# Causal attention in a two-layer block: masks of the score maxima in 64-row tiles, values of a chunk in one piece behind the maxima, first operands loaded a phase earlier

## The chip, the cores and the metric

The kernel is one launch on one core of one Trainium2 chip. The metric is device time in microseconds (us). The kernel before was timed three times: median 1604.92, from 1586.52 to 1610.77. All rows below are from one further, profiled execution of 1601.74 us, whose recorded span is 1600.1 us; the clock granted to TensorE over it was 0.815 of full speed on average.

## What is computed

Two layers, each an attention-like part and a mixture of experts, with modulated layer norms in front. The change touches only the first part of layer 0, causal attention over 4 batches of 1024 tokens, 16 heads of 8 channels:

```python
qkv = x @ W_attn + b_attn
q, k, v = jnp.split(qkv, 3, axis=-1)
q, k, v = (split_heads(q), split_heads(k), split_heads(v))   # 16 heads of D = 8
q = apply_p_rope(q, positions, D)
k = apply_p_rope(k, positions, D)
attn = jnp.einsum('bhqd,bhkd->bhqk', q, k) / jnp.sqrt(D)
attn = jnp.where(causal_mask, attn, jnp.finfo(attn.dtype).min)
attn = jax.nn.softmax(attn, axis=-1)
y = jnp.einsum('bhqk,bhkd->bhqd', attn, v)
return y @ W_proj + b_proj
```

The state-space part of layer 1, both mixtures of experts and their routing are the same text in both kernels.

## The kernel before

The program is a row of phases (`setup_phase`, `qkv_phase`, `attention_phase`, `project_phase` and the later ones). Each phase is a block: all engines meet at its end, and its semaphores are cleared by SyncE (SP).

**Projection (`qkv_phase`).** Eight steps of 512 tokens. In each, q and k are rotated and split into three bf16 terms whose sum is the f32 value; SP stores each term to `d.qk` in DRAM (three stores a step, L390). ScalarE's `high` (L352) for step s + 2 waits until the stores of step s have landed, since they leave from the same buffer.

**Attention (`attention_phase`).** The work comes in 16 quads, t = 0 to 15: one batch, four heads. A quad's operands sit in `qk[t % 4]`: 48 rows (six products of terms by 8 channels) for the heads x = 0, 1 at partitions 0 to 63 (s = 0), and the same for two more heads at partitions 64 to 127 (s = 1). Matmuls on them use half of the array each (`tile_position=(64 * s, 0)`, "row tiles" from here on), and the two halves run at the same time. SP loads a quad by 12 DMAs (L592): quads 0 and 1 at the phase's start, then eight small ones (L610) that fill two rows of ones in each buffer, then quads 2 and 3, and later quad t + 4 once quad t is done.

For each quad TensorE does three kinds of work, in one queue:

- **Maxima.** `s_item` (L644) computes the scores of 128 queries against up to 512 keys into one of two PSUM buffers `sps`, and VectorE reduces them to row maxima (L770). 20 such items make a quad. Where the piece touches the diagonal, two more matmuls (L648), 128 rows of an identity (`identb`) by 128 columns of a mask (`maskb`), one for each s, add -1e30 above it. 16 places of a quad have such a pair. When the 20 are done, the maxima are transposed (L655), split into two bf16 rows (L778, L780) and put by SP into rows 48 and 49 of the quad's operand (L602, `max_to_rows`).
- **Scores.** `scores(t, m)` (L683) computes the scores again, transposed, with the maxima and the rows of ones as 49th and 50th row, so that they come out with the maximum subtracted. 10 chunks (`CHUNKS`) of four heads ("units") make 27 items m of one or two units, which go by turns to the PSUM buffers `tpb` (one unit) and `tpa` (two). ScalarE exponentiates each item (L745) into `prob`; GpSimd clears diagonal blocks (L573).
- **Values.** `values` (L704) multiplies a chunk's `prob` by v, four heads side by side in 32-column tiles (`tile_position=(0, 32 * h)`), in f32, all 128 rows of the array. The sums are copied by ScalarE (L734), transposed by TensorE (L661, `o_item`) and divided on VectorE (L784, L788).

The order is written out: `_ring` puts the maxima of quad t + 1, the transposes and the outputs behind items of quad t by `place_of`. TensorE does, for each m: `scores(t, m)`, then the values that are due, then `ring(RING[t, m])`. The first quad's maxima and four items of the second one's come ahead of everything (`BEFORE`). Values of a chunk whose last score item is `LAST[c]` come in pieces of at most 256 columns: the first piece three items behind it, the others four; chunks 0 and 3, which open an output half, in one piece four items behind. `_ring` and `place_of` are the same text in both kernels.

Of the kernel before, what the change touches and what calls it, by code (L numbers as in the profile page):

```python
# [8 lines left out]
BF16 = mybir.dt.bfloat16  # L9
# [5 lines left out]
P = 128  # L15
# [95 lines left out]
def setup_phase(nc, w, d, m):  # L111
    with ExitStack() as ctx:
# [19 lines left out]
        with nc.Block() as block:  # L132
            @block.sync
            def _(sp):
                for l in range(2):
                    with nc.allow_non_contiguous_dma(reason="4 conditioning rows as columns"):
                        sp.dma_start(csT[:, l, :], d.c[l].rearrange("b f -> f b")).then_inc(c_in, 16)
                    sp.dma_start(wm[:, l, :], d.wmod[l]).then_inc(c_in, 16)
                sp.dma_start(w.x[:], d.x.rearrange("b (n p) c -> p (b n) c", p=P)).then_inc(x_in, 16)
                sp.dma_start(w.wqkv[:], d.w_attn).then_inc(attn_in, 16)  # L140
                sp.dma_start(brow[:], d.b_attn[0:2 * C].rearrange("(j c) -> j c", j=2)).then_inc(attn_in, 16)
                sp.dma_start(w.ident[:], d.ident).then_inc(attn_in, 16)
                sp.dma_start(w.bv[:], d.b_attn[2 * C:].rearrange("(o c) -> o c", o=1).to_broadcast([P, C])).then_inc(cst_in, 16)
# [12 lines left out]
                sp.wait_ge(cst_in, 16 * 11)  # L156
# [99 lines left out]
def qkv_phase(nc, w, d):  # L256
    with ExitStack() as ctx:
# [17 lines left out]
        with nc.Block() as block:  # L275
# [108 lines left out]
            def _(sp):  # L384
# [6 lines left out]
                staged(sp, NS, (0, store))  # L391
# [20 lines left out]
HALF_END = [2, 9]  # L412
WIDTH = [sum(p[2] for p in parts) for half, parts in CHUNKS]
# [63 lines left out]
def pieces_of(c):  # L477

    if c in (0, HALF_END[0] + 1):
        return [], CHUNKS[c][1]  # L480
    out = []
    for j, q0, n, col in CHUNKS[c][1]:
        for a in range(0, n, 256):
            out.append((j, q0 + a, min(256, n - a), col + a))
    return out[:1], out[1:]


def attention_phase(nc, w, d):
    with ExitStack() as ctx:
# [4 lines left out]
        qk = [sb(f"qk{b}", [P, 2, 2, T], BF16) for b in range(4)]  # L494
# [15 lines left out]
        max_hi, bias_gated, ones_in = sem("max_hi"), sem("bias_gated"), sem("ones_in")  # L510
        qk_in = [sem(f"qk_in{b}") for b in range(4)]
        m_in = [sem(f"m_in{b}") for b in range(4)]
        LOADED, ROWS = 12 * 16, 4 * 16
        PAIR = 2 * T
# [24 lines left out]
        with nc.Block() as block:  # L539
# [41 lines left out]
            def _(sp):  # L581
                def load(t):

                    b, quad, buf = t // NQ, t % NQ, qk[t % 4]
                    row = 0
                    for n, rows in enumerate((3, 2, 1)):
                        for side, term, step in ((0, n, 0), (1, 0, C * T)):
                            for s in range(2):
                                at = b * (3 * C * T) + quad * (HD * HQ * T) + (side * NB * 3 + term) * (C * T) + s * PAIR
                                src = bass.AP(d.qk.tensor, at, [[step, rows], [HQ * T, HD], [1, PAIR]])  # L590
                                lo = 64 * s + row * HD
                                sp.dma_start(buf[lo:lo + rows * HD, side].rearrange("p x t -> p (x t)"),  # L592
                                             src).then_inc(qk_in[t % 4], 16)
                        row += rows

# [9 lines left out]
                load(0)  # L605
                load(1)
                for b in range(4):
                    for s in range(2):
                        src = bass.AP(d.onesb.tensor, d.onesb.offset, [[PAIR, 2], [1, PAIR]])
                        sp.dma_start(qk[b][64 * s + KR:64 * s + KR + 2, 1].rearrange("p x t -> p (x t)"), src).then_inc(ones_in, 16)  # L610
                load(2)
                load(3)
                max_to_rows(0)
                for t in range(NQUAD):
                    if t + 1 < NQUAD:
                        max_to_rows(t + 1)
                    if t + 4 < NQUAD:

                        sp.wait_ge(t_ready, NTI * (t + 1))
                        load(t + 4)  # L620

            @block.tensor
            def _(pe):
# [11 lines left out]
                def s_item(t, n):  # L635
# [5 lines left out]
                    for at, x in enumerate(heads):  # L641
# [46 lines left out]
                def values(t, c, second):  # L688
                    half = CHUNKS[c][0]
                    if not second or not pieces_of(c)[0]:  # L690
                        if DIAGS[c]:
                            pe.wait_ge(masked, masks_until(t, c))
                        else:
                            pe.wait_ge(exp_done, exps_until(t, c))
                        if c == 0:
                            pe.wait_ge(v_copied, t + 1)
                        if c == 0 or c == HALF_END[0] + 1:

                            after(pe, o_out, 2 * t + half)
                    for j, q0, n, col in pieces_of(c)[second]:  # L700
                        o0 = q0 - half * ST
                        for u, (s, x) in enumerate(UNITS):
                            h = 2 * s + x
                            ins = nc.tensor.matmul(ops[32 * h:32 * h + 32, o0:o0 + n], vs[t % 2][:, j, h, :],  # L704
                                                   prob[:, PBUF[c] * HQ + u, col:col + n], start=c in (0, HALF_END[0] + 1),
                                                   stop=c in HALF_END, skip_group_check=True, tile_position=(0, 32 * h))
                    if second:
                        ins.then_inc(pv_done, 1)
# [12 lines left out]
                for t in range(NQUAD):  # L721
# [1394 lines left out]
def program(nc, d):  # L2116
# [12 lines left out]
    with ExitStack() as ctx:  # L2129
# [6 lines left out]
        w.identb, w.trib, w.onesb = (sb(n, [P, P], BF16) for n in ("identb", "trib", "onesb"))  # L2136
# [9 lines left out]
        w.maskb = sb("maskb", [P, P], BF16)  # L2146
# [11 lines left out]
        m.cols = sb("cols", [P, 6, NG])  # L2158
        with ExitStack() as first:
# [8 lines left out]
        attention_phase(nc, w, d)  # L2168
        project_phase(nc, w, d)
# [74 lines left out]
```

## Time and profile before

| | before |
|---|---|
| median of 3 runs (lowest, highest), us | 1604.92 (1586.52, 1610.77) |
| profiled execution, us (span) | 1601.74 (1600.1) |
| TensorE matmul / VectorE / ScalarE / GpSimd busy, share of span | 69% / 58% / 38% / 29% |
| row maxima L770, VectorE busy, us | 345.7 |
| exponentials L745, ScalarE busy, us | 193.1 + 127.9 |
| values L704, TensorE busy, us | 189.8 |
| score matmuls for the maxima L644, us | 143.8 |
| mask matmuls L648, us | 76.8 |
| scores L683, us | 85.9 + 80.6 |

Busy time of the matmuls of one line is the time in which at least one of them runs; matmuls overlap in the array, so that what an operation takes of TensorE is read from the distance between the starts of neighbours, not from its duration. Times in the rows are us from the span's start.

### The profile page before, as it was taken

Reading aid. Unit: us, or ns where it says so; the run is one execution under the profiler, and the core shown is the slowest. Engines: PE = TensorE matmul, PEld = TensorE weight load, DVE = VectorE, ACT = ScalarE, POOL = GpSimd, SP = SyncE. Lnnn points to the kernel's source line nnn. Section 1 sums busy time; section 2 is a strip of 40 time slices with the busy share of each in tenths; the row PEclk is TensorE's granted clock in tenths of the full one; section 3 lists DMA queues with packets and bytes.
Section 4 is the critical chain, followed back from the end, with each engine's and each line's share of the span. In section 5 each row is a group of like instructions: output and inputs, shape, how many; then the busy total and the mean of one; then the engine's idle time right before and its main releaser. Section 6 shows DMA issues by size and latency. Waiting matters only on the chain. (4 is left out here: it accounts for less than half of the span.)

```text
span 1600.1 us, 23683 instructions
## 1 busy us (share of the span) xinstructions
PE 1100.6 (69%) x8245; PEld 649.5 (41%) x8245; DVE 931.4 (58%) x1977; ACT 613.5 (38%) x1186; POOL 456.5 (29%) x482
## 2 busy tenths in 40 slices
PE   5570699999999999855985994054366530399990
PEld 5330123333333333245554884044353520177770
DVE  6582757777777777188223443898835820044444
ACT  1351146666666666723332552121012120144440
POOL 2133012112112112100773554118000157334440
PEclk8775569999999999975896997577687555599995
DMA  4622100001001000002111232202081131112215
GB/s 129 271 93 83 38 7 34 23 22 39 23 23 39 23 22 2 2 1 62 55 50 49 81 83 66 78 0 107 4 257 60 40 103 50 38 56 57 57 50 166
DMA packets 106868, 97.66 MB, mean 61 GB/s; under 512 B 15585, under 2 KB 94580, under 8 KB 106372
## 3 DMA queue, kind: packets, MB, share of 16 engines
q1 hardware_dynamic: 76932, 67.69, 13.8%
q0 software_dynamic: 8704, 17.97, 3.4%
q10 hardware_dynamic: 21120, 10.49, 2.3%
q8 instruction: 72, 1.18, 0.3%
q14 instruction: 40, 0.33, 0.1%
HBM read 53.37 MB, written 38.26 MB: 57 GB/s over the span
## 5 line engine op out<-in xcount | busy, mean ns | idle before, releaser
L770 DVE TENSOR_REDUCE part<-sps 128x2 f32<-128x1024 f32 (+2 forms) x320 | 345.7, 1115 | 139.4 <-PE sps L648 94.6
L745 ACT ACTIVATE prob<-tpa 128x1024 f32<-128x1024 f32 (+1 forms) x208 | 193.1, 928 | 105.3 <-PE tpa L683 105.1
L1408 DVE TENSOR_TENSOR ehid<-esg,epg 128x176 f32<-128x176 f32 (+1 forms) x144 | 61.8, 429 | 258.8 <-ACT esg L1389 256.6
L573 POOL TENSOR_SCALAR_AFFINE_SELECT prob<-prob 128x512 f32<-128x512 f32 x128 | 80.0, 637 | 444.4 <-ACT prob L745 444.4
L1375 POOL DMA_INDIRECT yk<-yo,place x144 | 143.9, 999 | 189.1 <-ACT yo L1397 188.5
L704 PE MATMUL ops<-prob,vs 128*32 128x256 f32 (+2 forms) x2304 | 189.8, 403 | 1.0 <-POOL prob L573 1.0
L644 PE MATMUL sps<-qk 48*128 48x512 bf16 (+3 forms) x768 | 143.8, 355 | 62.8 <-DMA qk<-in_onesb 39.8
L745 ACT ACTIVATE prob<-tpb 128x512 f32<-128x512 f32 (+1 forms) x224 | 127.9, 571 | 113.6 <-PE tpb L683 111.1
L1455 PE MATMUL epg<-up,xT 128*128 x576 | 161.6, 404 | 4.7 <-issue 1.7
L1293 POOL DMA_INDIRECT xg<-h,slot x128 | 123.9, 968 | 38.9 <-issue 37.8
L1445 PE MATMUL epT<-ident,xt 128*128 128x128 f32 x144 | 41.4, 287 | 121.1 <-DMA xt<-xg 111.8
L1474 PE MATMUL epd<-down,ehidT 128*128 (+1 forms) x720 | 106.3, 278 | 3.1 <-ACT yo L1397 2.0
L1455 PEld LDWEIGHTS epg<-up,xT 128*128 128x128 f32 x576 | 95.4, 196 | 28.1 <-issue 11.1
L644 PEld LDWEIGHTS sps<-qk 48*128 48x128 bf16 x768 | 38.3, 95 | 154.1 <-DVE part L770 69.8
L1474 PEld LDWEIGHTS epd<-down,ehidT 128*128 128x128 f32 (+1 forms) x720 | 91.8, 191 | 7.0 <-issue 6.5
L1389 ACT ACTIVATE esg<-epg 128x176 f32<-128x176 f32 (+1 forms) x144 | 56.3, 391 | 89.4 <-PE epg L1455 88.9
L683 PE MATMUL tpb<-qk 50*128 50x512 bf16 (+3 forms) x256 | 85.9, 356 | 6.4 <-DMA qk<-mrow 3.4
L1385 ACT COPY xT<-epT 128x128 f32<-128x128 f32 x144 | 37.3, 259 | 119.4 <-PE epT L1445 118.8
L683 PE MATMUL tpa<-qk 50*128 50x512 bf16 (+3 forms) x512 | 80.6, 333 | 1.1 <-ACT prob L745 0.5
L1397 ACT ACTIVATE yo<-epd,xt 128x128 f32<-128x128 f32 x144 | 52.9, 368 | 70.8 <-PE epd L1474 70.8
L648 PE MATMUL sps<-maskb,identb 128*128 128x128 bf16 x512 | 76.8, 235 | 0.0
L704 PEld LDWEIGHTS ops<-prob,vs 128*32 128x32 f32 x2304 | 46.1, 109 | 69.0 <-issue 58.0
(311 smaller groups left out, 1717.7 us busy)
## 6 DMA issues: line engine op xcount, KB each, us to landing
xg<-empty SPq DMA_DIRECT2D x2, 4680.0 KB, 18.2
xt<-xg SPq DMA_DIRECT2D x144, 65.0 KB, 1.8
gat<-yk ACTq DMA_DIRECT2D x32, 256.0 KB, 4.3
tz<-kpad SPq DMA_DIRECT2D x8, 1024.0 KB, 7.7
qk<-term SPq DMA_DIRECT2D x24, 256.0 KB, 2.1
qk<-qk SPq DMA_DIRECT2D x64, 96.0 KB
wr<-powr SPq DMA_DIRECT2D x8, 516.0 KB, 3.6
qk<-qk SPq DMA_DIRECT2D x64, 64.0 KB
```

Of the source, the lines that this page charges most:

```text
L573: nc.gpsimd.affine_select(out=blk, in_=blk, pattern=[[0, HQ], [1, P]], compare_op=ALU.is_ge, fill=0.0, base=0, channel_multiplier=-1).then ...
L644: ins = nc.tensor.matmul(out[:, s, at * wd:(at + 1) * wd], qk[t % 4][lo:lo + KR, 0, x, i * P:(i + 1) * P], qk[t % 4][lo:lo + KR, 1, x, c0: ...
L648: ins = nc.tensor.matmul(out[:, s, (at + 1) * wd - P:(at + 1) * wd], w.identb[:], w.maskb[:], start=False, stop=True, skip_group_check=True)
L683: ins = nc.tensor.matmul(slot_of(t, m)[:, bank, col:col + n], qk[t % 4][lo:lo + KR + 2, 1, x, j * P:(j + 1) * P], qk[t % 4][lo:lo + KR + 2 ...
L704: ins = nc.tensor.matmul(ops[32 * h:32 * h + 32, o0:o0 + n], vs[t % 2][:, j, h, :], prob[:, PBUF[c] * HQ + u, col:col + n], start=c in (0, ...
L745: nc.scalar.activation(prob[:, at:at + len(units), 0:n], slot_of(t, m)[:, :, 0:n], ACT.Exp, scale=float(HD) ** -0.5).then_inc(exp_done, 1)
L770: freed(nc.vector.tensor_reduce(to, src, AX.X, ALU.max, negate=True))
L1293: nc.gpsimd.indirect_dma_start(out=d.xg[layer], out_offset=bass.IndirectOffsetOnAxis(ap=w.slot[k][:, t:t + 1], axis=0), in_=w.h[:, t, :], ...
L1375: nc.gpsimd.indirect_dma_start(out=d.yk, out_offset=bass.IndirectOffsetOnAxis(ap=place[:, u:u + 1], axis=0), in_=yo[u][:], in_offset=None) ...
L1408: nc.vector.tensor_tensor(hid[u % 4][:], sg[u % 2][:], u_of(u % 2), ALU.mult).then_inc(hid_done, 1)
L1455: ins = nc.tensor.matmul((g_of, u_of)[k](u % 2), xT[u][:], rhs, start=True, stop=True)
L1474: ins = nc.tensor.matmul(pd[:, 0:C], hidT[u % 2][0:cw, m, :], wt[0:cw, m, :], start=m == 0, stop=m == M - 1)
```

## The change

In four parts; L numbers of the kernel after are given in brackets.

1. **Masks.** `identb` and `maskb` are replaced by `half`, which holds rows 0 to 63 (u = 0) and rows 64 to 127 (u = 1) of both, once on partitions 0 to 63 and once on 64 to 127. A mask is now two pairs of matmuls in the row tiles of the scores: one pair of 64 rows by 128 columns, one of 64 rows by 64 columns (L648).
2. **Values.** `pieces_of` is gone. A chunk's values go in one piece for each of its parts (L704), three items behind its last score item (chunks 0 and 3: four, as before).
3. **Order within an item.** The maxima of the ring come before the values.
4. **Loads.** The four `qk` buffers and their semaphores live from before the projection. The rows of ones are loaded at the start of the projection, and quads 0 to 3 (all of batch 0) in its steps 2 to 5, 12 DMAs behind the stores of each step. TensorE waits for the rows of ones behind `BEFORE`, no longer ahead of it.

```diff
@@ setup_phase @@
-                sp.dma_start(w.identb[:], d.identb).then_inc(cst_in, 16)
-                sp.dma_start(w.maskb[:], d.maskb).then_inc(cst_in, 16)
+                for n, src in enumerate((d.identb, d.maskb)):
+                    for lo in (0, 64):
+                        sp.dma_start(w.half[lo:lo + 64, n], src.rearrange("(u r) k -> r u k", u=2)).then_inc(cst_in, 16)
@@ qkv_phase @@
-                staged(sp, NS, (0, store))
+                for b in range(4):
+                    for s in range(2):
+                        src = bass.AP(d.onesb.tensor, d.onesb.offset, [[PAIR, 2], [1, PAIR]])
+                        sp.dma_start(w.qk[b][64 * s + KR:64 * s + KR + 2, 1].rearrange("p x t -> p (x t)"), src).then_inc(w.ones_in, 16)
+
+                def first_loads(b, u):
+
+                    if b == 1 and u == 0:
+                        for half in range(2):
+                            sp.wait_ge(stored[half], 16 * 3)
+                    if b > 0 and 2 * b + u < 6:
+                        load_quad(sp, w, d, 2 * b + u - 2)
+                staged(sp, NS, (0, store), (0, first_loads))
@@ attention_phase, SyncE @@
-                load(0)
-                load(1)
-                for b in range(4):
-                    for s in range(2):
-                        src = bass.AP(d.onesb.tensor, d.onesb.offset, [[PAIR, 2], [1, PAIR]])
-                        sp.dma_start(qk[b][64 * s + KR:64 * s + KR + 2, 1].rearrange("p x t -> p (x t)"), src).then_inc(ones_in, 16)
-                load(2)
-                load(3)
                 max_to_rows(0)
@@ attention_phase, TensorE @@
-                        for s in range(2 * diag):
-                            ins = nc.tensor.matmul(out[:, s, (at + 1) * wd - P:(at + 1) * wd], w.identb[:], w.maskb[:],
-                                                   start=False, stop=True, skip_group_check=True)
+                        for u in range(2 * diag):
+
+                            for s in range(2):
+                                lo = 64 * s
+                                ins = nc.tensor.matmul(out[:, s, (at + 1) * wd - P + 64 * u:(at + 1) * wd], w.half[lo:lo + 64, 0, u, :],
+                                                       w.half[lo:lo + 64, 1, u, 64 * u:], start=False, stop=u == 1,
+                                                       skip_group_check=True, tile_position=(lo, 0))
...
-                    for j, q0, n, col in pieces_of(c)[second]:
+                    for j, q0, n, col in parts:
...
                 def after_item(t, m):
-                    for back, second in ((4, 1), (3, 0)):
-                        tt, mm = (t, m - back) if m >= back else (t - 1, m - back + NTI)
-                        if 0 <= tt < NQUAD and mm in LAST:
-                            c = LAST.index(mm)
-                            if pieces_of(c)[second]:
-                                values(tt, c, second)
                     ring(RING[t, m])
-
-                pe.wait_ge(ones_in, 8 * 16)
+                    for c in range(NCH):
+                        at = NTI * t + m - LAST[c] - (4 if c in OPENING else 3)
+                        if at % NTI == 0 and 0 <= at // NTI < NQUAD:
+                            values(at // NTI, c)
+
                 ring(BEFORE)
+                pe.wait_ge(w.ones_in, 8 * 16)
```

**How the order moves, TensorE.** These are rows of TensorE's program in one quad of the steady loop, from item m = 8 to item 10; `sps`, `tpa`, `tpb` are the PSUM buffers named above, `ops` the sums of the values. Before:

```order
L683 MATMUL tpb<-qk 128x512
L704 MATMUL ops<-prob,vs 32x256 x4
L644 MATMUL sps<-qk 128x512 x2
L683 MATMUL tpa<-qk 128x512 x2
L704 MATMUL ops<-prob,vs 32x128 x4
L644 MATMUL sps<-qk 128x384 x2
L648 MATMUL sps<-maskb,identb 128x128 x2
L683 MATMUL tpb<-qk 128x512
L704 MATMUL ops<-prob,vs 32x256 x4
```

And in the changed kernel, the same three items of the same quad:

```order
L684 MATMUL tpb<-qk 128x512
L641 MATMUL sps<-qk 128x512 x2
L704 MATMUL ops<-prob,vs 32x384 x4
L684 MATMUL tpa<-qk 128x512 x2
L641 MATMUL sps<-qk 128x384 x2
L648 MATMUL sps<-half 128x128 x2
L648 MATMUL sps<-half 128x64 x2
L684 MATMUL tpb<-qk 128x512
L704 MATMUL ops<-prob,vs 32x256 x4
L704 MATMUL ops<-prob,vs 32x128 x4
```

Chunk 1's values (256 and 128 columns in two visits) have become one piece of 384 columns behind the maxima of item 8, item 9 has no values any more, and chunk 2's two parts stand behind one another in item 10. A mask is four matmuls in two pairs instead of one pair.

**How the order moves, SyncE.** The end of the projection and the start of attention on SP's queue, where `qk<-term_0` to `term_2` are the stores of a step's three terms, `qk<-qk` the loads of a quad and `qk<-mrow` the rows of maxima. Before:

```order
L390 DMA qk<-term_2 128x2x512
L275 UNCONDITIONAL_BRANCH
L257 ISA x16
L2159 ISA
L580 UNCONDITIONAL_BRANCH
L592 DMA qk<-qk 24x1x2048 x4
L592 DMA qk<-qk 16x1x2048 x4
L592 DMA qk<-qk 8x2048 x4
```

And in the changed kernel, from a step of the projection on:

```order
L391 DMA qk<-term_0 128x2x512
L391 DMA qk<-term_1 128x2x512
L391 DMA qk<-term_2 128x2x512
L504 DMA qk<-qk 24x1x2048 x4
L504 DMA qk<-qk 16x1x2048 x4
L504 DMA qk<-qk 8x2048 x4
L391 DMA qk<-term_0 128x2x512
...
L276 UNCONDITIONAL_BRANCH
L258 ISA x16
L2160 ISA
L599 UNCONDITIONAL_BRANCH
L607 DMA qk<-mrow 1x16x128 x8
```

The 48 loads of the first four quads, which stood behind the block's start, now stand between the stores of steps 2 to 5; the first thing on SP in attention is the rows of maxima.

## Rows read from the trace of the kernel before

**Rows 1.** Busy time by stretch; columns are named in the first line.

```profile
core 0: us, PE busy (x) PEld busy (x) DVE busy (x) ACT busy (x) POOL busy (x), PEclk, DMA share, GB/s
134.00:150.00 16.00, 0.00 (x0) 0.00 (x0) 0.00 (x0) 1.28 (x1) 13.33 (x13) 0.50 0.19 64
150.00:162.00 12.00, 0.00 (x0) 0.00 (x0) 0.00 (x0) 0.00 (x0) 0.00 (x0) 0.50 0.20 74
162.00:175.00 13.00, 10.11 (x52) 3.03 (x52) 10.86 (x11) 0.00 (x0) 0.00 (x0) 0.50 0.18 70
175.00:192.70 17.70, 10.17 (x50) 2.92 (x49) 13.81 (x16) 0.00 (x0) 0.00 (x0) 0.50 0.06 24
226.60:243.60 17.00, 17.00 (x111) 4.24 (x112) 7.56 (x8) 7.92 (x11) 3.14 (x5) 0.50 0.09 28
269.30:627.90 358.60, 344.11 (x3372) 121.89 (x3373) 278.68 (x325) 241.84 (x348) 64.12 (x109) 1.00 0.08 26
627.90:654.40 26.50, 24.89 (x247) 8.48 (x248) 17.06 (x21) 19.87 (x29) 5.36 (x10) 1.00 0.01 2
654.40:680.80 26.40, 22.05 (x228) 7.40 (x228) 1.65 (x6) 20.20 (x30) 5.58 (x9) 1.00 0.01 2
```

**Rows 2.** Timeline around the start of attention: start, us, engine, line; idle before.

```profile
134.56 1.84 POOL L543 MEMSET vs<- 128x1024 f32 x2 [9.51 <-POOLq L275]
...
135.54 14.32 SPq L592 DMA_DIRECT2D qk<-qk  x24
...
149.90 2.33 SPq L610 DMA_DIRECT2D qk<-in_onesb  x8
...
162.13 0.29 PE L644 MATMUL sps<-qk 48*128 48x128 bf16 x2 [39.78 <-DMA qk<-in_onesb]
...
192.71 0.61 PE L683 MATMUL tpb<-qk 50*128 50x512 bf16 x1 [3.37 <-DMA qk<-mrow]
...
236.82 0.63 PE L683 MATMUL tpb<-qk 50*128 50x512 bf16 x1
```

**Rows 3.** Timeline of SP's queue, two steps of the projection.

```profile
101.09 8.88 SPq L390 DMA_DIRECT2D qk<-term  x4
109.61 8.87 SPq L390 DMA_DIRECT2D qk<-term  x4
```

**Rows 4.** Timeline of TensorE's matmuls in the steady loop.

```profile
403.49 1.07 PE L704 MATMUL ops<-prob,vs 128*32 128x512 f32 x8
404.49 0.39 PE L683 MATMUL tpa<-qk 50*128 50x512 bf16 x2
...
405.82 0.39 PE L683 MATMUL tpb<-qk 50*128 50x512 bf16 x1
406.14 0.64 PE L704 MATMUL ops<-prob,vs 128*32 128x256 f32 x8
406.71 0.39 PE L644 MATMUL sps<-qk 48*128 48x512 bf16 x2
407.03 0.28 PE L648 MATMUL sps<-maskb,identb 128*128 128x128 bf16 x2
407.25 0.39 PE L683 MATMUL tpa<-qk 50*128 50x512 bf16 x2
...
414.52 0.34 PE L683 MATMUL tpa<-qk 50*128 50x256 bf16 x4
414.69 0.38 PE L644 MATMUL sps<-qk 48*128 48x512 bf16 x2
...
422.42 0.39 PE L644 MATMUL sps<-qk 48*128 48x512 bf16 x2
422.65 0.32 PE L683 MATMUL tpb<-qk 50*128 50x384 bf16 x1
```

**Rows 5.** Waits between engines from 240 to 640 us: total, times, longest.

```profile
PE sps L644 <- DVE part L770: 14.6, 27, 0.8
```

**Rows 6.** Timeline of ScalarE, items m = 11 and 12 of a quad.

```profile
401.11 1.02 ACT L745 ACTIVATE prob<-tpa 128x1024 f32<-128x1024 f32 x1 [0.36 <-PE tpa L683]
402.03 0.58 ACT L734 COPY osb<-ops 128x512 f32<-128x512 f32 x1
402.50 0.62 ACT L745 ACTIVATE prob<-tpb 128x512 f32<-128x512 f32 x1
```

More of the change, by code:

```diff
@@ L474, with load_quad @@
         MAX_AT[_it[1]] = _n
[L477 to L485, printed above, removed]
+PAIR = 2 * T
+def load_quad(sp, w, d, t):
+    b, quad, buf = t // NQ, t % NQ, w.qk[t % 4]
+    row = 0
+    for n, rows in enumerate((3, 2, 1)):
+        for side, term, step in ((0, n, 0), (1, 0, C * T)):
+            for s in range(2):
+                at = b * (3 * C * T) + quad * (HD * HQ * T) + (side * NB * 3 + term) * (C * T) + s * PAIR
+                src = bass.AP(d.qk.tensor, at, [[step, rows], [HQ * T, HD], [1, PAIR]])
+                lo = 64 * s + row * HD
+                sp.dma_start(buf[lo:lo + rows * HD, side].rearrange("p x t -> p (x t)"), src).then_inc(w.qk_in[t % 4], 16)
+        row += rows
 def attention_phase(nc, w, d):
@@ L492, in attention_phase @@
         sem = lambda n: semaphore_of(nc, ctx, n)
-        qk = [sb(f"qk{b}", [P, 2, 2, T], BF16) for b in range(4)]
+        qk = w.qk
         vs = [sb(f"vs{p}", [P, TPB, HQ, 32]) for p in range(2)]
@@ L509, in attention_phase @@
                                                      sem("rec_done"), sem("zeroed"))
-        max_hi, bias_gated, ones_in = sem("max_hi"), sem("bias_gated"), sem("ones_in")
-        qk_in = [sem(f"qk_in{b}") for b in range(4)]
+        max_hi, bias_gated = sem("max_hi"), sem("bias_gated")
+        qk_in = w.qk_in
         m_in = [sem(f"m_in{b}") for b in range(4)]
         LOADED, ROWS = 12 * 16, 4 * 16
-        PAIR = 2 * T
         diags_before = [sum(DIAGS[:c]) for c in range(NCH + 1)]
@@ L581, in _ @@
             def _(sp):
[L582 to L587, printed above, removed]
-                            for s in range(2):
[L589 to L594, printed above, removed]
                 def max_to_rows(t):
@@ L619, in _ @@
                         sp.wait_ge(t_ready, NTI * (t + 1))
-                        load(t + 4)
+                        load_quad(sp, w, d, t + 4)
             @block.tensor
@@ L646, in s_item @@
                                                    skip_group_check=True, tile_position=(lo, 0))
-                        for s in range(2 * diag):
-                            ins = nc.tensor.matmul(out[:, s, (at + 1) * wd - P:(at + 1) * wd], w.identb[:], w.maskb[:],
-                                                   start=False, stop=True, skip_group_check=True)
+                        for u in range(2 * diag):
+                            for s in range(2):
+                                lo = 64 * s
+                                ins = nc.tensor.matmul(out[:, s, (at + 1) * wd - P + 64 * u:(at + 1) * wd], w.half[lo:lo + 64, 0, u, :],
+                                                       w.half[lo:lo + 64, 1, u, 64 * u:], start=False, stop=u == 1,
+                                                       skip_group_check=True, tile_position=(lo, 0))
                     filled(ins)
@@ L686, in scores, with values @@
                     ins.then_inc(t_ready, 1)
[L688 to L699, printed above, removed]
-                    for j, q0, n, col in pieces_of(c)[second]:
+                def values(t, c):
+                    half, parts = CHUNKS[c]
+                    if DIAGS[c]:
+                        pe.wait_ge(masked, masks_until(t, c))
+                    else:
+                        pe.wait_ge(exp_done, exps_until(t, c))
+                    if c == 0:
+                        pe.wait_ge(v_copied, t + 1)
+                    if c in OPENING:
+                        after(pe, o_out, 2 * t + half)
+                    for j, q0, n, col in parts:
                         o0 = q0 - half * ST
@@ L2135, in program @@
         w.ident, w.flip = sb("ident", [P, P]), sb("flip", [P, P])
-        w.identb, w.trib, w.onesb = (sb(n, [P, P], BF16) for n in ("identb", "trib", "onesb"))
+        w.trib, w.onesb = (sb(n, [P, P], BF16) for n in ("trib", "onesb"))
         w.iota, w.octal = sb("iota", [P, P + 1]), sb("octal", [P, UN])
@@ L2145, in program @@
         w.wo, w.bo = sb("wo", [P, C]), sb("bo", [P, C])
-        w.maskb = sb("maskb", [P, P], BF16)
+        w.half = sb("half", [P, 2, 2, P], BF16)
         w.scattered = [[ctx.enter_context(nc.semaphore(f"scattered{k}_{layer}")) for k in range(2)] for layer in range(2)]
@@ L2158, in program @@
         m.cols = sb("cols", [P, 6, NG])
+        operands = ExitStack()
+        w.qk = [operands.enter_context(nc.sbuf_tensor(f"qk{b}", [P, 2, 2, T], BF16)) for b in range(4)]
+        w.qk_in = [semaphore_of(nc, operands, f"qk_in{b}") for b in range(4)]
+        w.ones_in = semaphore_of(nc, operands, "ones_in")
         with ExitStack() as first:
@@ L2168, in program @@
         attention_phase(nc, w, d)
+        operands.close()
         project_phase(nc, w, d)
```

9 lines of the change are left out of this document (4 added, 5 removed).

## The prediction, made before the changed kernel was run

> **What bounds the kernel now.** I read the busy time by stretch first, since the whole-program shares mix phases with different limits. In the 12 quads from 269.3 to 627.9 us [rows 1] TensorE is busy 344.11 of 358.60 us (96%), VectorE 278.68 (78%), ScalarE 241.84 (67%). Per quad that is a period of 29.88 us, with 28.68 of TensorE, 23.22 of VectorE and 20.15 of ScalarE. The list of waits from 240 to 640 us agrees: what TensorE waits for is VectorE's reduction, 14.6 us in 400 [rows 5], about 1.1 us a quad. So the loop is TensorE's, with VectorE 6.7 us behind it. The reader should take both numbers: the first says that work taken off TensorE shortens the loop, the second how far.
>
> The second thing is a hole. Attention begins at 134.56 us (GpSimd's first work), SP issues 24 loads in 14.32 us, then the ones, and TensorE's first matmul starts at 162.13, released by the rows of ones [rows 2]. In 134 to 162 us TensorE and VectorE do nothing at all, and from 162 to 192.7 us, the first quad's maxima, VectorE is busy 24.67 of 30.7 us while TensorE's clock is at 0.50, which is 1.2 GHz [rows 1]. There VectorE sets the pace.
>
> **Masks.** Read starts, not durations [rows 4]. A pair of score matmuls of 512 columns takes 0.23 us when more row-tile work follows (422.42 to 422.65), but 0.32 us when the full-array mask follows (406.71 to 407.03); the mask pair then takes 0.22 us (407.03 to 407.25). So a mask costs 0.22 + 0.09 = 0.31 us. The new one stays in the row tiles: 128 and then 64 columns in both halves at once. Nearest row: four matmuls on `tpa`, 256 and 128 columns in each half, take 0.17 us (414.52 to 414.69), each with its weight load, so 0.057 us per 128 columns. By columns alone 192 of them cost 0.085 us. I take 0.11 us, two times the 128-column share, because a 64-column matmul may be too short to hide the next weight load; the upper bound is 0.22 us, the present pair. Saved: 0.20 us a place, 16 places a quad, 3.2 us (between 1.4, if the new mask costs 0.22, and 3.6).
>
> The Trainium skill, "TensorE: Matmul & The Clock Gate", section "LDWEIGHTS (loading the stationary operand)", speaks against this part: a weight load takes its columns divided by 1.2 GHz however few rows it has, 107 ns for 128 columns, and halving the rows doubles the loads. By that figure two loads per half cost 0.21 us and the saving per place is 0.10 us. The trace leans the other way: in the 0.17 us above each half loaded 128 columns of weights twice.
>
> **Values.** 256 columns take 0.57 us (406.14 to 406.71), 512 take 1.00 (403.49 to 404.49) [rows 4], so a visit has a fixed cost of 2 x 0.57 - 1.00 = 0.14 us, and it makes the row-tile work ahead of it drain too: 0.32 us for 512 score columns (405.82 to 406.14) instead of 0.23. Together 0.23 us. Visits per quad fall from 18 to 10: six chunks that came in two pieces come in one, and chunks 2 and 8 have their two parts in one visit. Saved: 8 x 0.23 = 1.8 us.
>
> **What that leaves in the loop.** TensorE's work per quad becomes 28.68 - 3.2 - 1.8 = 23.7 us, beside 23.2 of VectorE. They are level, and TensorE works strictly in order with two `sps` buffers and two score buffers, so waits must grow. Two sources:
>
> - ScalarE. Values now come in lumps, 10 items of 27 have them, and between lumps TensorE runs out of score buffers. Items 11 to 13 are the worst place: TensorE has about 1.4 us of work in them, ScalarE an exponential of 1.02, an output copy of 0.58 and an exponential of 0.62 [rows 6]. Item 13 needs the buffer of item 11, item 14 that of item 12. Followed that costs 1.0 us; items 3 to 5, with the other output copy, 0.7 us. Sum 1.7.
> - VectorE. The maxima stand ahead of the values, so a wait for `sps` now delays the values and scores behind it. Today's 1.1 us a quad [rows 5] cannot fall much when VectorE has 23.2 us to do; part of it coincides with the ScalarE waits. I take 1.0.
>
> Period: 23.7 + 1.7 + 1.0 = 26.4 us, 3.5 less. Floor: VectorE's 23.2 + today's 1.1 = 24.3. Top: the mask at 0.22 us (+1.8) gives 28.2.
>
> **The loads.** With the operands in place TensorE starts at about 134.6 instead of 162.13: 27.5 us. What hides them: a projection step is 109.61 - 101.09 = 8.52 us long and SP issues three stores in it [rows 3], the first two steps in question looking alike. A load takes 14.32 / 24 = 0.60 us of SP [rows 2], so 12 loads take 7.2 us. They stand behind a step's last store, so the next step's first store is about 5 us late, the second about 1, the third on time; the only one who waits for them is ScalarE, two steps (over 8 us) later. Cost nothing. If a load took 0.3 us more, each of four steps would grow by up to 2.5 us, +10 in all. The rows of ones and quads 1 to 3 are wanted only later. GpSimd's first 13 us of work [rows 1] now lies beside the first reductions; nobody waits for it before the first masked chunk. In setup two more DMA issues on SP stand ahead of later loads: +1.
>
> **The sum**, stage by stage, against the profiled execution's 1601.74 us:
>
> - start of attention: -27.5
> - first maxima, 162.13 to the first scores at 192.71 [rows 2]: VectorE's pace, 24.67 us busy and about 3.4 us of waiting for the maxima's rows. Half of the remaining idle time goes: -1.5
> - quad 0 (192.71 to 236.82, its first score matmul to the next quad's [rows 2]), nearly all at the low clock: drains are as long as before and columns twice, so the saving is about the same: -5. Quad 1 (to 269.3): -4
> - quads 2 to 13: 12 x 3.5 = -42
> - quad 14 (26.50 us [rows 1]) has 8 mask places: 1.6 + 1.8, less a wait of 0.9: -2.5
> - quad 15 to the end of attention (26.40 us [rows 1]) has no maxima. TensorE is busy 22.05 and ScalarE 20.20; values fall by 1.8, but the lumps starve ScalarE between items: -0.5
> - setup: +1
>
> Sum -82, so 1601.7 - 82 = 1519.7, **1520 us**. The profiled execution lies 3 us below the median of the runs shown, within their spread of 24.
>
> **The rivals.**
>
> 1. *The loop meets VectorE's floor.* Waits on ScalarE coincide with those on VectorE: 24.3 us a quad, 12 x 2.1 = 25 less: 1495. For it: VectorE has maxima in its buffers during each lump. Against: the two output copies.
> 2. *TensorE saves less or waits more.* The mask costs 0.22 us, or lumps leave 2 us more of waits: 28.2 us a quad, 12 x 1.8 = 22 more: 1542.
> 3. *Loads lengthen the projection.* SP is full (7.2 + 3 x 0.36 of 8.52 us): +10, 1530. Against: slack of a step.
> 4. *The loop is unmoved* and only the start is gained: 1601.7 - 27.5 - 1.5 + 1 = 1574. For it: nothing but that VectorE and ScalarE might interlock with TensorE in order; against: 96% busy.
> 5. *The other side: the clock.* With TensorE at about 90% busy instead of 96, its clock could fall to 0.50 in the steady loop. Quad 0 at the low clock would take about 39 us, 12.5 more than 26.4. From seven such quads on (82 / 12.5) the kernel is not faster, with ten it is 2.7% slower; with all 14 it is 1694 us. For it: from 226.60 to 243.60 us the clock is 0.50 although TensorE is busy all 17.00 us [rows 1]. Against: in quads 14 and 15 TensorE is busy 24.89 of 26.50 and 22.05 of 26.40 us, 84% in the last, at 1.00 throughout.
>
> The Trainium skill's page "TensorE: Matmul & The Clock Gate", section "What's actually happening", has activity release the throttle and idleness bring it back. The 28 idle us at 0.50 agree; the 17.00 busy us at 0.50 do not, which is why rival 5 keeps a chance.
>
> **How the numbers follow.** The forecast's own case (25.5 to 27.4 us a quad, loads hidden) has 0.50, its own range 1509 to 1532. Rival 1 has 0.15, rival 2 0.20, rival 3 0.08, rival 4 0.03, rival 5 0.04. The length of the low-clock stretch at the start may move by 15 us, about 7 us of time. The range reaches over rivals 1 and 2: 1492 to 1546. Two per cent, about what a measurement of this kernel tells from no change, is 32 us, so faster needs less than 1573. Only rivals 4 and 5 can miss that: faster 0.93, same 0.04, slower 0.03.
>
> **What would show it.** Right: the first score matmul within a few us of attention's first GpSimd work; stores of the projection at most 6 us late and its end unmoved; mask pairs about 0.05 us apart, the score pair ahead of them without its 0.09; 18 visits become 10; a period of 26.4 us with waits of TensorE for ScalarE around the two output copies. Wrong: a period under 25 or over 27.5 us, ACT's `high` waiting for stores, or a granted clock of 0.50 after the second quad.

## The result, and the profile after

| | before | after |
|---|---|---|
| median, us (10 runs each) | 1608.65 | 1544.21 |
| lowest to highest | 1586.52 to 1613.86 | 1535.88 to 1553.64 |
| profiled execution's span | 1600.1 | 1537.3 |

The ratio is 0.965, 95% interval 0.960 to 0.970. The change is faster, as forecast, but by 3.5% where the forecast was 5.3%. 1520 was forecast, with a range of 1492 to 1546. The median lies 24 us above the forecast; the kernel before also came out slower here than the 1604.92 us shown ahead of the prediction, and the ratio on those 1604.92 us gives 1548.6, just above the range. Several terms of the sum missed, in both directions, so the stages come first. Ratios are of fast runs alone, and beside e11 and e12 five runs of the kernel before at 1611 to 1613 us count as slow; with them these two ratios would be about 0.5% lower.

Busy time by stretch of the changed kernel, columns as in [rows 1]: the stretch in which attention used to begin, the start of the first maxima, the first quad at either clock, quads 2 to 13, quad 14, and the last quad to its last transposes.

```profile
134.00:150.00 16.00, 0.00 (x0) 0.00 (x0) 2.45 (x2) 2.09 (x2) 0.00 (x0) 0.50 0.38 136
150.00:162.00 12.00, 8.32 (x80) 3.84 (x80) 11.01 (x11) 1.28 (x1) 11.77 (x13) 0.50 0.01 1
178.40:190.30 11.90, 11.15 (x79) 4.46 (x83) 9.09 (x9) 6.12 (x9) 2.50 (x5) 0.50 0.01 1
190.30:210.60 20.30, 17.07 (x200) 6.81 (x194) 17.91 (x21) 13.28 (x19) 2.30 (x5) 1.00 0.01 2
237.90:565.80 327.90, 290.29 (x3180) 116.17 (x3181) 276.98 (x325) 234.86 (x348) 63.85 (x109) 1.00 0.08 28
565.80:591.80 26.00, 22.22 (x215) 7.76 (x215) 16.10 (x21) 19.43 (x29) 5.29 (x10) 1.00 0.01 1
591.80:622.20 30.40, 24.30 (x164) 6.40 (x164) 1.10 (x4) 19.95 (x30) 5.58 (x9) 0.83 0.01 1
```

| stage | before, us | after, us | change | forecast |
|---|---|---|---|---|
| to attention's first work | 134.6 | 150.0 | +15.4 | +1 (setup) |
| from there to the first scores | 58.1 | 28.4 | -29.7 | -29 |
| quad 0 / quad 1 | 44.1 / 32.5 | 32.1 / 27.3 | -12.0 / -5.2 | -5 / -4 |
| quads 2 to 13 | 358.6 | 327.9 | -30.7 | -42 |
| quad 14 | 26.5 | 26.0 | -0.5 | -2.5 |
| quad 15 to the last transposes | 25.5 | 30.1 | +4.6 | -0.5 |
| the rest of the program | 920.2 | 915.4 | -4.8 | 0 |

The first line is the largest miss. SP's queue in the timeline of the changed kernel, steps 2 to 7 of the projection (L504 are the loads, L391 the stores):

```profile
91.60 7.20 SPq L504 DMA_DIRECT2D qk<-qk  x12
98.85 1.44 SPq L391 DMA_DIRECT2D qk<-term  x3
100.33 7.84 SPq L504 DMA_DIRECT2D qk<-qk  x12
108.21 3.76 SPq L391 DMA_DIRECT2D qk<-term  x3
112.02 9.09 SPq L504 DMA_DIRECT2D qk<-qk  x12
121.15 3.29 SPq L391 DMA_DIRECT2D qk<-term  x3
124.47 9.81 SPq L504 DMA_DIRECT2D qk<-qk  x12
134.33 8.67 SPq L391 DMA_DIRECT2D qk<-term  x6
```

```profile
109.80 2.18 SPq L391 DMA_DIRECT2D qk<-term  x1
```

The first load takes the 7.2 us that I had read, the fourth 9.81, and three stores grow from 1.44 to over 3 us. The row by itself is one of them: 2.18 us for one issue. So the issuing itself is held up. The stores also land late: the trace has the third store of a step landing 11.7 and 12.0 us after its issue began (109.80 to 121.52, 122.29 to 134.30), where it took 2.1 us before the first load. ScalarE then stands where I said nobody would; its row among the waits from 110 to 151 us:

```profile
ACT term L353 <- DMA qk<-term: 15.8, 2, 8.5
```

That is two waits of 7.3 and 8.5 us for stores of two steps earlier, 15.8 us together against 15.4 lost. The prediction had named this, "ACT's `high` waiting for stores", as a sign that it was wrong.

What a mask costs now, and what a chunk in two parts, is in the timeline of TensorE's steady loop:

```profile
438.14 0.39 PE L684 MATMUL tpa<-qk 50*128 50x512 bf16 x2
438.36 0.33 PE L641 MATMUL sps<-qk 48*128 48x384 bf16 x2
438.53 0.25 PE L648 MATMUL sps<-half 64*128 64x128 bf16 x4
438.62 0.38 PE L684 MATMUL tpb<-qk 50*128 50x512 bf16 x1
438.92 0.86 PE L704 MATMUL ops<-prob,vs 128*32 128x256 f32 x16
439.71 0.39 PE L684 MATMUL tpa<-qk 50*128 50x512 bf16 x2
```

From start to start: 0.17 us for 384 score columns, with nothing added ahead of the masks, then 0.09 us for all four mask matmuls. In each half that is 192 columns at the rate of those 384. I had taken 0.11. And the waits around the output copy, a little later in the same timeline:

```profile
441.28 0.39 PE L684 MATMUL tpa<-qk 50*128 50x512 bf16 x2 [0.50 <-ACT prob L742]
...
442.26 0.39 PE L684 MATMUL tpb<-qk 50*128 50x512 bf16 x1 [0.37 <-ACT prob L742]
```

### The profile page after: what moved, and what is told of

Same layout as the page of the kernel before. It is cut to its first block and busy times, and to the rows that moved or that the text cites. A ratio compares the mean times of both kernels' runs of the same rounds, so it can differ in the third digit from the quotient of the medians.

```text
span 1537.3 us, 23174 instructions
## 1 busy us (share of the span) xinstructions
PE 1006.2 (65%) x7989; PEld 632.9 (41%) x7989; DVE 928.2 (60%) x1977; ACT 603.6 (39%) x1186; POOL 454.9 (30%) x482
## 5 line engine op out<-in xcount | busy, mean ns | idle before, releaser
L641 PE MATMUL sps<-qk 48*128 48x512 bf16 (+3 forms) x768 | 145.0, 344 | 60.8 <-PEq L276 32.1
L704 PE MATMUL ops<-prob,vs 128*32 128x512 f32 (+3 forms) x1536 | 160.6, 506 | 1.5 <-POOL prob L592 1.5
L641 PEld LDWEIGHTS sps<-qk 48*128 48x128 bf16 x768 | 48.6, 96 | 98.6 <-DVE part L767 53.0
L684 PEld LDWEIGHTS tpa<-qk 50*128 50x128 bf16 x512 | 25.1, 94 | 123.7 <-ACT prob L742 96.2
L1442 PEld LDWEIGHTS epT<-ident,xt 128*128 128x128 f32 x144 | 20.8, 145 | 131.0 <-DMA xt<-xg 119.2
```

The lines of the kernel that those rows point to most:

```text
L641: ins = nc.tensor.matmul(out[:, s, at * wd:(at + 1) * wd], qk[t % 4][lo:lo + KR, 0, x, i * P:(i + 1) * P], qk[t % 4][lo:lo + KR, 1, x, c0: ...
L684: ins = nc.tensor.matmul(slot_of(t, m)[:, bank, col:col + n], qk[t % 4][lo:lo + KR + 2, 1, x, j * P:(j + 1) * P], qk[t % 4][lo:lo + KR + 2 ...
L1442: nc.tensor.transpose(pT[:, 0:P], xt[u][:, 0:C], w.ident[:]).then_inc(in_ps, 1)
```

## The experiments

Ratios are to the kernel before on the same chip; "first work" is GpSimd's first in attention, and the stages are of one profiled execution each. "Period" is the mean over quads 2 to 13.

| run | median, us | ratio (interval) | first work | period | last quad |
|---|---|---|---|---|---|
| changed kernel | 1544.21 | 0.965 (0.960 to 0.970) | 150.0 | 27.33 | 30.1 |
| e1 masks only | 1544.2 | 0.959 (0.955 to 0.963) | 132.7 | 26.86 | 25.5 |
| e2 values only | 1590.98 | 0.988 (0.984 to 0.991) | 134.2 | 29.70 | 32.7 |
| e3 loads only | 1579.48 | 0.984 (0.979 to 0.989) | 149.9 | 29.88 | 25.5 |
| e4 loads spread | 1531.22 | 0.951 (0.947 to 0.954) | 136.9 | 27.32 | 32.7 |
| e5 pieces, maxima first | 1537.69 | 0.959 (0.950 to 0.968) | 150.2 | 27.10 | 27.0 |
| e6 one piece, values first | 1529.28 | 0.953 (0.943 to 0.962) | 149.8 | 26.31 | 33.0 |
| e7 masks, four spread loads | 1526.42 | 0.951 (0.942 to 0.960) | 138.2 | 26.86 | 27.0 |
| e8 masks, two loads | 1521.69 | 0.950 (0.940 to 0.959) | 136.0 | 26.86 | 25.5 |
| e9 changed, quad 15 in pieces | 1552.16 | 0.970 (0.963 to 0.976) | 151.6 | 27.33 | 27.2 |
| e10 combined | 1517.93 | 0.948 (0.943 to 0.953) | 134.2 | 26.31 | 35.1 |
| e11 combined, quads 14, 15 in pieces | 1511.71 | 0.947 (0.941 to 0.953) | 133.5 | 26.31 | 25.5 |
| e12 changed, quads 14, 15 in pieces | 1543.2 | 0.965 (0.958 to 0.973) | 151.4 | 27.33 | 25.5 |

**One part at a time.** Three kernels are the one before with one part of the change each.

> The kernel before with the new masks alone (half-array pairs of 128 and 64 columns). Values, order and loads as before. Theory: a mask now costs about 0.09 us on TensorE instead of 0.31, so TensorE's work per steady quad falls by about 3.5 us from 28.7 and the period from 29.88 to 26.5 to 27.0 us, VectorE (23.2 us) being next; attention still starts its first matmul near 162 us. In all about 45 us less, ratio 0.972. Rival: the loop's gain needs the values in one piece as well; then the period stays above 28.5 us and the ratio above 0.985.

```diff
-                        for s in range(2 * diag):
+                        for u in range(2 * diag):
...
+                            for s in range(2):
...
```

The period is 26.86 us, in the expected band. The total fell by more than expected (0.959 for 0.972), since quads 0 and 1 also shrank, from 44.1 and 32.5 us to 32.0 and 26.9, with the clock up 11 us after the first scores instead of 24. The masks alone are as fast as the whole change.

> The kernel before with the values in one piece and the maxima ahead of them; masks and loads as before. Theory: eight visits fewer take 1.8 us off TensorE's 28.7 per quad, but lumps of about 1 us make TensorE and ScalarE wait for each other (over 2 us a quad), so the period is 29.0 to 29.9 us, and the last quad, which has no maxima, is 3 to 5 us longer than before (26.4 to about 30). Ratio 0.995 to 1.003. Rival: the lumps are harmless and the period falls by the full 1.8 us to 28.1, ratio 0.985.

```diff
                 def after_item(t, m):
-                    for back, second in ((4, 1), (3, 0)):
...
                     ring(RING[t, m])
+                    for c in range(NCH):
...
```

The steady loop did as the theory said (29.70 us). The total, 0.988, lies between the theory's range and the rival's 0.985, but not for the rival's reason: quads 0 and 1 fell from 44.1 and 32.5 us to 38.4 and 29.7. In both kernels the clock rose to 1.00 at 216 us; before, it was lost again at 226.6 [rows 1], here it was kept. The last quad grew by 7.2 us.

> The kernel before with the early loads alone. Theory: attention's first GpSimd work moves from 134.6 to about 150 us, since the loads stand in the DMA engines ahead of the projection's stores, and TensorE's first score matmul from 162 to about 150; the loop keeps its 29.88 us. In all 12 us less, ratio about 0.992. Rival: only together with the other parts does the projection stretch; then it stays at 134.6 and the ratio is 0.983.

```diff
-                staged(sp, NS, (0, store))
+                staged(sp, NS, (0, store), (0, first_loads))
...
```

First work at 149.9: the longer projection comes from the loads alone. The loop is untouched. The total fell by 25 us in the profile, twice what was expected, again because quad 0 took 35.2 us instead of 44.1 with its clock up 10 us after its first scores instead of 24. The parts' ratios multiply to 0.93, the whole gave 0.965: they do not add. In the profiled executions they sum to 88 us where the whole gave 63, and 20 of the 25 us between lie in quads 0 and 1, which gained 17.7, 8.5 and 11.5 us in the parts and 17.2 in the whole: the parts shorten the same low-clock time.

**What a load costs.** Same bytes, same time on SP, another shape:

> The changed kernel, with the first four quads loaded by 24 DMAs of 8 rows each instead of 12 of 24, 16 and 8 rows. Same bytes, and about the same time on SP's queue (24 issues of about 0.30 us instead of 12 of 0.60). Theory A: a load takes 10 to 12 us in the DMA engines because a DMA of 24 rows runs on 3 of the 16 engines and one of 16 rows on 2, while one of 8 rows runs on 8; then each load takes under 7 us, the stores behind it land in time, attention starts at 135 to 139 us instead of 150, and the whole is 11 to 15 us faster than the changed kernel (ratio to before about 0.956). Theory B: SP's issue time is what lengthens the projection (12 issues and three stores in a step of 8.5 us); then attention still starts at 148 us or later and the ratio stays 0.965.

```diff
-                        load_quad(sp, w, d, 2 * b + u - 2)
+                        load_terms(sp, w, d, 2 * b + u - 2)
...
+                for r in range(rows):
+                    src = bass.AP(d.qk.tensor, at + r * step, [[HQ * T, HD], [1, PAIR]])
...
```

SP's queue and GpSimd's first work in the timelines of that kernel:

```profile
91.40 8.08 SPq L519 DMA_DIRECT2D qk<-qk  x24
99.53 1.56 SPq L391 DMA_DIRECT2D qk<-term  x3
...
121.66 8.68 SPq L519 DMA_DIRECT2D qk<-qk  x24
130.38 3.55 SPq L391 DMA_DIRECT2D qk<-term  x6
```

```profile
136.88 1.84 POOL L578 MEMSET vs<- 128x1024 f32 x2 [13.48 <-POOLq L276]
```

SP spends as much time on the four loads (34.3 us in all against 33.9), yet three stores go out in 1.5 us and attention starts 13.1 us earlier. Theory A holds, B falls. The Trainium skill, "DMA: Bandwidth & Descriptors", section "Why a DMA increments its semaphore by 16 and not by 1", says how many engines a DMA gets: the largest number up to 16 that divides the slowest dimension of both sides. For the old loads that is 3, 2 and 8, for the new ones 8. The trace agrees as far as it goes: in the hole of the kernel before the 16 engines are busy 0.19 to 0.20 [rows 1], about three of them. The packets that the trace records say it more closely: from 137.5 to 162 us of the kernel before, exactly three were under way for 61% of the time, two for 18%, eight for 7%. From 100 to 134 us of the kernel with 8-row loads, eight is the commonest number (25% of the time) and three stands for 4%.

How much it costs depends on how many loads there are, and not in proportion. Both kernels below also have the new masks and the old values:

> New masks, values as before, and only quads 0 and 1 loaded in the projection, by the changed kernel's 12 DMAs each; quad 2 is loaded at the start of attention and quad 3 behind the first maxima's rows. Theory: two loads fit into the slack of the projection, so attention starts at 134 to 136 us and its first score matmul with it: about 1518 us, ratio 0.943. Rival: any load ahead of stores lengthens the projection in proportion (15 us for four, so 7 to 8 us for two); then attention starts at 141 us or later, 1525 us.

```diff
-                    if b > 0 and 2 * b + u < 6:
+                    if b > 0 and 2 * b + u < 4:
```

First work at 136.0 us against 132.7 to 134.6 without early loads: two loads fit nearly, four do not (+15 to +17).

> New masks and early loads by 24 DMAs of 8 rows, with the values and their order as before the change. Theory: the gains add, since the one lies in the loop and the other at the start: period 26.86 us as with the masks alone, attention starts at 137 us with the first score matmul, 24 us ahead of the masks alone. About 1520 us, ratio 0.944. Rival: the low clock at the start is lengthened by the earlier start and takes some of it back: 1530 or more.

It joins the loads of e4 and the masks of e1. The period is as expected; the span is 1525 us in the profile, between the theory and its rival, as quad 0 took 35.6 us instead of 32.0 (the clock came up 22 us after the first scores, not 11).

**The values: the piece or the order.** Two more kernels fill the square.

> The changed kernel with the values again in pieces of at most 256 columns, three and four items behind, but still behind the maxima of the step. Theory A: the single piece is what costs (lumps of 1 us in which ScalarE runs out of scores); the period falls from 27.33 to 26.6 to 27.0 us although TensorE has more work, and the last quad to the end of attention takes 25.5 us again instead of 30.1, at a clock of 1.00; 10 to 12 us faster than the changed kernel, ratio to before about 0.958. Theory B: the order is what costs (a wait for VectorE now holds up the values); then the period stays at 27.3 us or above and the ratio at 0.965.

```diff
                     ring(RING[t, m])
-                    for c in range(NCH):
...
+                    for back, second in ((4, 1), (3, 0)):
...
```

> The changed kernel with its values in one piece but ahead of the maxima of the step, as before. Theory A (the single piece costs): the period is 27.3 us or more and the last quad long, ratio 0.965 to 0.970. Theory B (the order costs): the period falls to 26.8 us or less, ratio 0.958.

```diff
                 def after_item(t, m):
-                    ring(RING[t, m])
                     for c in range(NCH):
...
+                    ring(RING[t, m])
```

Busy time of quads 2 to 13 (columns as above) with pieces and values first (e1), pieces and maxima first (e5), and one piece and values first (e6); the changed kernel's 327.90 us stand above.

```profile
248.00:570.30 322.30, 306.69 (x3757) 117.03 (x3757) 276.57 (x325) 237.98 (x348) 64.09 (x109) 1.00 0.09 29
```

```profile
236.90:562.10 325.20, 306.11 (x3756) 124.19 (x3757) 277.94 (x325) 237.31 (x348) 64.05 (x109) 1.00 0.09 29
```

```profile
237.00:552.70 315.70, 286.52 (x3182) 110.32 (x3184) 275.26 (x325) 234.80 (x348) 64.04 (x109) 1.00 0.09 30
```

The period of 27.10 us in e5 lies between its two theories, the 26.31 of e6 is what its theory B said. My theory A fell for the loop. The single piece gains 0.55 us a quad (26.86 to 26.31); it is the maxima ahead of the values that cost, 1.02 us with single pieces (26.31 to 27.33) and 0.24 with small ones. The larger waits of TensorE from 240 to 560 us, in the changed kernel and then with the values first:

```profile
PE sps L641 <- DVE part L767: 14.6, 47, 0.4
PE tpa L684 <- ACT prob L742: 10.4, 24, 0.5
PE tpb L684 <- ACT prob L742: 9.7, 23, 0.5
```

```profile
PE sps L641 <- DVE part L767: 9.9, 37, 0.4
PE tpa L684 <- ACT prob L742: 9.6, 25, 0.4
PE tpb L684 <- ACT prob L742: 8.7, 24, 0.4
```

Per quad that is 34.7 / 11.7 = 2.97 us with the maxima first and 28.2 / 12.2 = 2.31 with the values first (320 us hold so many quads), 0.66 more, 0.44 of it for VectorE; TensorE's busy time is 0.31 us longer (290.29 / 12 against 286.52 / 12). Together 0.97 of the 1.02; why the busy time differs stays open. ScalarE's waits are there in either order (1.72 and 1.50 us a quad), so the order is not what causes them.

**The last quad.** Theory A did hold here: with small pieces it is 25.5 to 27.0 us, with single ones 30 to 33, of which 10.2 to 17.1 us are at 0.50. With small pieces the clock is not quite safe either: e5 and e7 have 3.4 us at 0.50 there, e1 and e8, whose last quad is the same code as in e7, have none. In the changed kernel the clock falls 1.3 us into the last quad; TensorE had been busy 4.52 of the 6.10 us before:

```profile
587.00:593.10 6.10, 4.52 (x46) 1.35 (x38) 0.00 (x0) 4.71 (x8) 2.49 (x4) 1.00 0.02 3
593.10:603.30 10.20, 9.18 (x42) 1.93 (x41) 0.55 (x2) 5.39 (x9) 2.49 (x4) 0.50 0.01 2
```

> The changed kernel with the values of the last quad alone in pieces of at most 256 columns. Theory A: the single pieces leave TensorE waiting for ScalarE in the quad that has no maxima, and its clock then falls; with pieces the last quad to the last transposes takes 25.5 to 27 us instead of 30.1 and the 10 us at a clock of 0.50 shrink to 3.5 us or nothing. The loop keeps 27.33 us; 3 to 5 us faster in the profile. Theory B: the clock falls there by chance; then the last quad stays at 30 us or more.

```diff
-                        if at % NTI == 0 and 0 <= at // NTI < NQUAD:
+                        if at % NTI == 0 and 0 <= at // NTI < NQUAD - 1:
...
```

> What the runs so far point to: new masks; values in one piece but ahead of the maxima, in pieces in the last quad; quads 0 and 1 alone loaded in the projection, by 24 DMAs of 8 rows. Theory: the parts add: attention's first work at 133 to 135 us, a period of 26.31 us, a last quad of 25.5 us. Against the kernel with masks and two early loads that is 12 x 0.55 = 6.6 us and 1 to 2 us at the start less: about 1507 us in the profile, ratio to before about 0.943 and certainly below the 0.9594 of the masks alone. Rival: the last quad or the first one meets the low clock again and takes 5 us back, ratio 0.950.

Its edits are those of e4, e6, e8 and e9. In e9 the last quad shrank to 27.2 us, though the total did not follow: the median rose by 8 us over the changed kernel. In e10 the same edit left the quad at 35.1 us, so the rival of e10 held (0.948, where 0.943 was expected). That looked like chance. The stretches say more; first those of e10, then the same place with masks alone:

```profile
561.30:567.50 6.20, 4.31 (x33) 1.08 (x33) 0.00 (x0) 4.77 (x8) 1.84 (x3) 1.00 0.01 3
567.50:594.80 27.30, 26.87 (x174) 7.28 (x176) 1.10 (x4) 15.09 (x21) 3.71 (x6) 0.50 0.00 1
```

```profile
595.40:601.60 6.20, 5.32 (x50) 1.71 (x51) 0.00 (x0) 5.04 (x9) 1.88 (x3) 1.00 0.00 0
601.60:621.00 19.40, 16.55 (x180) 5.70 (x178) 1.10 (x4) 15.15 (x22) 3.73 (x6) 1.00 0.01 2
```

Before the clock fell from 1.00 to 0.50, from 2.4 to 1.2 GHz, TensorE had been busy 4.31 of 6.20 us; with masks alone it was busy 5.32 us there and kept its clock. The hole lies in items 2 to 5 of the last quad, where chunk 9 of quad 14 now comes in one piece. The same hole stands in e9, at the same place:

```profile
593.90:600.10 6.20, 4.28 (x28) 0.94 (x28) 0.00 (x0) 4.77 (x8) 1.87 (x3) 0.93 0.01 3
```

There the clock fell too, but for 3.4 us, in e4 (busy 4.33 us) for 17.1, in e10 for 27.3. So the hole goes with the fall; how long the clock stays low is not explained by it. The next two runs put quad 14 in pieces too:

> The combined kernel of the run before, with the values of quads 14 and 15 in pieces instead of quad 15 alone. In that run the clock fell to 0.50 at 567.5 us for 27.3 us, behind the last quad's first 6.2 us, in which TensorE was busy 4.31 us; there chunk 9 of quad 14 still came in one piece. With masks alone it was busy 5.32 us of the same 6.2 and kept its clock. Theory A: the clock falls because of what TensorE leaves idle there; with that chunk in pieces it is busy over 5 us again, the clock stays at 1.00 (or falls for at most 3.5 us) and the last quad to the last transposes takes 25.5 to 27 us instead of 35.1: about 1506 us in the profile, ratio to before 0.940. Theory B: the fall has another cause (chance, the time since the start); then it is there again and the ratio is 0.948.

> The changed kernel with the values of quads 14 and 15 in pieces; everything else as changed. Theory A: as above, the last quad takes 25.5 to 27 us instead of 30.1 and there is no low clock before 615 us but for 3.5 us; the loop stays at 27.33 us. Theory B: 10 us or more at the low clock in the last quad, as in the changed kernel.

```diff
-                        if at % NTI == 0 and 0 <= at // NTI < NQUAD - 1:
+                        if at % NTI == 0 and 0 <= at // NTI < NQUAD - 2:
...
```

In both the last quad is 25.5 us and stays at 1.00, as theory A said. Its two stretches in e11:

```profile
563.10:569.30 6.20, 5.34 (x50) 1.72 (x51) 0.00 (x0) 5.04 (x9) 1.27 (x2) 1.00 0.00 0
569.30:588.60 19.30, 16.46 (x179) 5.68 (x178) 1.10 (x4) 15.15 (x22) 3.71 (x6) 1.00 0.00 1
```

The totals did not follow. The program behind the last transposes is the same code, but took 10 us longer in e12 than in the changed kernel; first e12, then the changed kernel:

```profile
617.40:1542.80 925.40, 542.60 (x3460) 436.87 (x3458) 469.66 (x1341) 242.01 (x654) 326.93 (x312) 0.76 0.24 68
```

```profile
622.20:1537.30 915.10, 531.43 (x3457) 428.35 (x3457) 467.21 (x1341) 242.00 (x654) 326.65 (x312) 0.78 0.24 69
```

It is mostly TensorE's busy time that differs, by 11 us, with a mean clock of 0.76 instead of 0.78: the first long low-clock stretch there lasts from 639.5 to 707.8 us in e12 and from 644.3 to 695.5 in the changed kernel. What sets its length was not tried. e11 still has the lowest median of the study, 1511.71 us, and at 0.947 (0.940 was expected) is clearly below the changed kernel's 0.965; against e10 and e8 its interval leaves it open.

## Why the prediction was right or wrong

The profiled execution is 62.8 us shorter where 82 were forecast. The 19 us between are a balance: 14 were lost ahead of attention, 11 in the loop, seven in quads 14 and 15, and 13 came back in quads 0 and 1 and in the rest of the program, which the sum did not have. Those 13 are luck.

- **TensorE bounds the loop, VectorE next: right.** Masks alone moved the period from 29.88 to 26.86 us.
- **Masks: right.** 0.09 us instead of 0.11 by the starts. Over a quad TensorE's busy time fell by 3.1 us with masks alone (344.11 to 306.69 us in twelve quads), where 3.2 was forecast. The Trainium skill's 107 ns for a weight load of 128 columns ("TensorE: Matmul & The Clock Gate", section "LDWEIGHTS (loading the stationary operand)"), which the prediction weighed against this part, does not hold here: both pairs of a mask start within 0.09 us, and even one such load between them would be longer.
- **Values: the saving was there, the order's cost was mis-sized.** From e1 to e6 TensorE's busy time fell by 1.7 us a quad (306.69 to 286.52 us in twelve), where 1.8 was forecast; 1.1 of it came back as waits. With the maxima first it is 24.2 us where 23.7 was forecast, 0.3 of that from the order. Waits were put at 2.7 us a quad and came to 3.1. ScalarE's share, 1.7, is as forecast, and its waits before items 13 and 14 came as followed, 0.87 us for 1.0. VectorE's came to 1.25 for the 1.0 taken, and nothing was set down for the longer busy time. Against values first the order costs 1.02 us a quad, while the prediction gave it next to nothing of its own. Period 27.33, not 26.4, at the edge of the forecast's own case (25.5 to 27.4): 11 us.
- **"Cost nothing", the early loads: wrong, the step that failed.** I divided SP's 14.32 us by 24 and took the issue time for the price of a load. Its price in the DMA engines was in my own rows: the rows of ones were issued by 152.23 us and had landed only at 162.13 [rows 2], behind two loads begun at 135.54. That is 26.6 us for two loads, over 12 each against steps of 8.52 us. By that estimate four of them need some 16 us more than the steps have; 15.4 were lost. It is a rough one, since two loads, by the same working 8 us too long, cost 1.4 to 3.3 (e8). The side sum of "+10" for a load 0.3 us longer does not come out either: 7.2 + 3.6 + 1.1 less 8.52 is 3.4 us a step, not 2.5. Rival 3 had the place and the wrong engine, SP, and so a price of 10 and a chance of 0.08.
- **Start of attention to the first scores: right** (-29.7 for -29); the gain of 27.5 us from the hole was real and half of it was paid back ahead of it.
- **Quad 0: mis-sized, 12 us for 5.** Its low clock ended 12 us after the first scores instead of 24 and did not come back; the 7 us that I allowed for this in the range came in full.
- **Quad 14: mis-sized.** TensorE's busy time fell by 2.7 us (24.89 to 22.22) where 3.4 was forecast, and its waits grew by 2.2 instead of 0.9.
- **The last quad: wrong.** "-0.5" saw the lumps starve ScalarE but not that TensorE, waiting in turn, would lose its clock: 10.2 us at 0.50, +4.6. Rival 5 had the mechanism and placed it in the steady loop, where it never came.

## What to carry to other kernels

Before moving a DMA ahead of others, take its price from issue to landing behind a backlog, not from its issue; here a shape whose outer dimension is 3 or 2 had two or three packets under way most of the time, and cutting it into 8-row pieces gave back 13 us. Where two engines are level, test each part alone: here one of three parts was as fast alone as the whole, and one order undid more than the merged pieces brought. A loop edit must also be read in its last pass, where the cover is gone.

## What the runs showed that I had not expected

SP's issue of one store, 0.36 us before the first load, took up to 2.18 us behind the loads of the changed kernel, and one load 3.50. Cut into 8-row pieces the loads left no issue in these steps over 0.75 us. And at a hole of under 2 us in a quad's beginning the clock fell to 1.2 GHz, which cost up to 9.6 us there (35.1 us against 25.5): in e10 it stayed low for 27.30 us, of which TensorE was busy 26.87, and in e9, behind the same hole, for 3.4.
